# A graph and mixture-of-experts kernel: GpSimd fills 400 two-byte numbers behind each unconditional row gather

**Trace summary.** The page is one execution under the profiler, slowest core; times in us unless marked ns, Lnnn a source line. Parts: engine busy times, 40 slices in busy tenths (PEclk is TensorE's granted clock), DMA queues, the critical chain, the costliest instruction groups (busy, mean ns, idle before and its releaser), DMA issues.

```text
span 2643.3 us, 26543 instructions
## 1 busy us (share of the span) xinstructions
PE 1373.6 (52%) x6717; PEld 1074.6 (41%) x6717; DVE 1264.1 (48%) x2568; ACT 772.2 (29%) x2841; POOL 1156.4 (44%) x1213
## 2 busy tenths in 40 slices
PE   6997300254554445544544555545454545454577
PEld 2443100143444334444434445444343444444465
DVE  5341134345654355553445555445444454555573
ACT  3542110122323123332212333233222323333351
POOL 0546275746434554343545434443444444444400
PEclk9999655577877678777667877777777777777798
DMA  4645752423222222122222222222222222222200
GB/s 119 194 147 151 226 165 71 108 59 91 61 55 61 79 76 68 55 62 56 74 70 75 64 56 62 65 64 56 61 65 64 62 62 62 60 62 62 62 5 3
DMA packets 85962, 206.12 MB, mean 78 GB/s; under 512 B 31329, under 2 KB 43214, under 8 KB 81784
## 3 DMA queue, kind: packets, MB, share of 16 engines
q0 software_dynamic: 57360, 152.01, 21.6%
q10 hardware_dynamic: 9452, 33.82, 4.1%
q1 hardware_dynamic: 18980, 18.80, 2.7%
HBM read 164.02 MB, written 40.46 MB: 77 GB/s over the span
## 4 chain that ended last, share of the span: by engine, by line
another core or an unknown queue 30%; PE 18%; issue 17%; DVE 13%; ACT 7%; DVEq 2%; ACTq 1%; DMA 0%; POOL 0%; POOLq 0%
PE y_ps L1450 10%; PE hid_ps L1436 7%; DVE fold_ps L1028 4%; ACT rows L1356 4%; DVE rows L1024 3%; ACT hT L1346 3%; DVE xo L1197 1%; DVE rden L1013 1%; DVEq L966 1%; DVE fold_ps L1024 0%; DVEq L53 0%; DMA node_row<-node_tab,idx_st 0%; DVE er_hot L981 0%; PE zt_ps L1460 0%
## 5 line engine op out<-in xcount | busy, mean ns | idle before, releaser
L878 POOL DMA_INDIRECT rows<-table,idx_st x1008 | 964.2, 957 | 556.1 <-issue 308.2
L1450 PE MATMUL y_ps<-w,hT 128*128 128x256 f32 (+1 forms) x1920 | 564.9, 452 | 667.6 <-ACT hT L1346 473.2
L1450 PEld LDWEIGHTS y_ps<-w,hT 128*128 128x128 f32 (+1 forms) x1920 | 413.4, 224 | 776.4 <-ACT hT L1346 490.3
L1436 PE MATMUL hid_ps<-zT,w 128*128 128x128 f32 (+1 forms) x3840 | 540.7, 296 | 321.0 <-issue 320.7
L1436 PEld LDWEIGHTS hid_ps<-zT,w 128*128 128x128 f32 x3840 | 516.4, 211 | 355.6 <-issue 343.9
L1346 ACT ACTIVATE hT<-hid_ps,b1t 128x128 f32<-128x128 f32 (+1 forms) x960 | 269.8, 366 | 1300.8 <-remote 1050.8
L1028 DVE TENSOR_TENSOR fold_ps<-rows,fold_ps 128x780 f32<-128x780 f32 (+1 forms) x348 | 326.2, 937 | 53.1 <-remote 31.5
L1356 ACT ACTIVATE rows<-rows,ex 128x65 f32<-128x65 f32 x1320 | 328.8, 349 | 30.3 <-issue 28.3
L886 POOL DMA_INDIRECT out_dram<-xo,oid x30 | 29.9, 995 | 569.5 <-DVE oid L1203 536.9
L1197 DVE SCALAR_TENSOR_TENSOR xo<-y_ps,cw,xo 128x256 f32<-128x256 f32 (+1 forms) x240 | 115.9, 483 | 271.6 <-PE y_ps L1450 192.0
L586 PE MATMUL feat_ps<-wc,xnT 128*125 128x512 f32 x480 | 222.3, 607 | 14.5 <-issue 12.3
(11 more groups left out here) (185 smaller groups left out, 916.2 us busy)
## 6 DMA issues: line engine op xcount, KB each, us to landing
table<-stage ACTq DMA_DIRECT2D x30, 924.0 KB
rows<-table,idx_st POOLq DMA_INDIRECT x1008
w<-in_L_ffn_W_dram SPq DMA_DIRECT2D x16, 512.0 KB
node_tab<-x_all SPq DMA_DIRECT2D x3, 1120.0 KB
table<-stage ACTq DMA_DIRECT2D x30, 107.2 KB
x_all<-in_x_dram SPq DMA_DIRECT2D x2, 1120.0 KB
wc<-_L_gnn_conv_weights_dram ACTq DMA_DIRECT2D x2, 1024.0 KB, 9.4
x_all<-in_x_dram SPq DMA_DIRECT2D x2, 560.0 KB
```

The source lines that it names most:

```text
L878: q.indirect_dma_start(buf[:, k, :], None, table, bass.IndirectOffsetOnAxis(idx[:, col + k:col + k + 1], 0)).then_inc(landed, 16)
L1436: last = t.matmul(hid_ps[e % 2][:, m * P:m * P + n], w1[:, e, k, m * P:(m + 1) * P], zT[:, k, 0:n], start=(k == 0), stop=(k == KD - 1))
L1450: last = t.matmul(y_ps[p % 2][0:n, (e % 2) * D:(e % 2 + 1) * D], hT[e % 2][:, k, 0:n], w2[:, e, k, :], start=(k == 0), stop=(k == KH - 1))
```

**Timings so far.**

- time, median of 3 runs: 2637.93 us
- the profiled execution: its time, its span: 2645.0 us, 2643.3 us
- TensorE (PE) busy: 1373.6 us, 52%
- VectorE (DVE) busy: 1264.1 us, 48%
- GpSimd (POOL) busy: 1156.4 us, 44%
- ScalarE (ACT) busy: 772.2 us, 29%
- mean granted TensorE clock, of full speed: 0.754
- bytes moved, mean rate: 206.12 MB, 78 GB/s

**Task.**

```python
# graph layer, on xn = layernorm(x); edges come sorted by destination
feat_all = jnp.einsum('ni,rhid->rnhd', xn, conv_weights)      # 8 relations, 4 heads, 64 wide
feat_src_e = feat_all[edge_type, edge_src]                    # one row per edge
feat_dst_e = feat_all[edge_type, edge_dst]
el = jnp.sum(feat_src_e * attn_l[edge_type], axis=-1)
er = jnp.sum(feat_dst_e * attn_r[edge_type], axis=-1)
e  = leaky_relu(el + er, negative_slope=0.2)
ex = jnp.exp(e - segment_max(e, edge_dst)[edge_dst])
alpha = ex / segment_sum(ex, edge_dst)[edge_dst]
x = x + segment_sum(alpha[..., None] * feat_src_e, edge_dst).reshape(N, 256) + h_bias

# experts, on xf = layernorm(x)
probs = softmax(xf @ gate_w + gate_b)
cw = the two largest of probs, at their places, zero elsewhere
for e in range(8):
    acc += cw[:, e:e+1] * (gelu(xf @ W1[e] + b1[e]) @ W2[e] + b2[e])
x = x + acc
```

**Patch.** Behind each of the 28 unconditional row gathers of a window GpSimd writes zeros to 400 bf16 numbers per partition of a tile that nothing reads. The last fill of each set raises a semaphore, and GpSimd waits for it before the next set. In phase 1 a like fill follows each of the 30 gathers of edge lists.

```diff
+        spacer = dchunk[:].rearrange("p j e -> p (j e)")[:, 0:W * 200].bitcast(BF16).rearrange("p (w e) -> p w e", w=W)
...
                 g.indirect_dma_start(idx_all[:, w, :], None, edge_row.rearrange("(n o) -> n o", o=1),
                                      bass.IndirectOffsetOnAxis(rank_sb[:, w, 1:2].bitcast(U32), 0)
                                      ).then_inc(idx_in, 16)
+                g.memset(spacer[:, w, :], 0.0)
             pool.wait_ge(idx_in, 16 * W)
...
+    PAUSE = 400
+    spacer = sb("spacer", [P, SLOTS, PAUSE], BF16)
...
+    spaced = sem("spaced")
...
             for s in range(PAIRED):
+                after(pool, spaced, w * PAIRED + s)
                 if not isinstance(w, int) or w >= 2:
                     pool.wait_ge(freed, (w - 2) * PAIRED + (s + 1))
                     alone(pool, pool_passed)
                 lo = s * SLOTS
-                gather(rows[par], row_landed[par][s], idx_st[par], range(lo, lo + (HALF if s == 3 else SLOTS)))
+                for k in range(lo, lo + (HALF if s == 3 else SLOTS)):
+                    gather(rows[par], row_landed[par][s], idx_st[par], (k,))
+                    last = q.memset(spacer[:, k - lo, :], 0.0)
+                last.then_inc(spaced, 1)
```

**After the run.** The edit saved 19.0% of the run time.

The changed kernel takes 2135.53 us (median of 4 runs, 2134.36 to 2146.79) against 2638.89 us for the kernel before in the same series: a ratio of 0.8099, 95% interval 0.8073 to 0.8126. The profiled execution took 2145.1 us from first to last instruction, 498.2 us less than the 2643.3 us of before.

What follows compares the result with a forecast made beforehand. It took the gathers' delay of other engines, not GpSimd's work, to bound a window; from 2637.93 us, about 155 us saved over 29 windows and about 10 us paid in phase 1 gave 2490 us, range 2300 to 2720.

Steps and rivals of the forecast that it cites:

- GpSimd's gathers hold the other engines back, and GpSimd's own work does not bound a window: In windows of about 72 us, gathers delay other engines' instructions; GpSimd itself waits 15.04 us for the scatter.
- A fill takes 0.27 to 0.44 us, and a paced gather comes every 1.6 us: Fills of 400 numbers behind 28 of some 34 gathers add 10 us of GpSimd time a window, which its waits hold.
- Slower gathers of fewer bytes in phase 1 held nothing up: In phase 1, 31 gathers at 1.24 us each ran while TensorE stayed busy, issuing 413 instructions in 70 us.
- Phase 1 pays about 10 us: The 30 fills added in phase 1 cost about 10 us.
- Less than half of the relief comes, 5 to 6 us in each of 29 windows: Of some 28 us of slow issue per window, pacing saves 5 to 6 us, about 155 us over 29 windows.
- the bound of a fully relieved window: If pacing works, GpSimd's own 34 x 1.26 + 10 + 3 = 56 us, or VectorE's chain, bounds a window.
- The strongest way to the other side: Instructions trickle while gathers are in flight, however spaced; each window grows 10 us, about 2930 us; chance of slower 0.30.
- The prediction read the trickle as instructions that arrive late: During a window's gathers TensorE starts one instruction every 1.4 us, because the stream of gathers keeps instructions back.

**Why the prediction had the direction right and the size wrong.**

The main cause of the 19% is that the gathers no longer follow each other faster than every 1.40 us. Before, GpSimd issued a row gather every 1.25 us in unbroken streams, mostly of 28 to 38; in most streams TensorE and ScalarE began to start only one instruction in 1.4 us, or none, some 10 us into the stream, VectorE some 20 us into it, and this lasted until 4.9 us (behind 28 gathers) to 6.4 us (behind 38) after its end. With a fill behind each gather the step is 1.56 us and most of the stall is gone: the unexplained idle time ahead of the first expert matmuls fell from 320.7 to 2.3 us, and a window from 75.7 to 58.0 us. That it is the time between neighbouring gathers was shown from four sides. Fills of 8 numbers, which leave the step at 1.26 us, took 2607.58 us; fills of 200, with a step of 1.40 us, took 2186.13 us; fills of 400 in one partition, with a step of 1.54 us, took 2116.50 us; and the same 400-number fills put behind the 28th gather of a window in one piece took 2561.91 us. The kernel before took 2630.66 to 2645.38 us beside these. Where each gather's 1.40 us is spent was not found.

The prediction was 2490 us, between 2300 and 2720; measured were 2135.53 us. Point by point:

- **GpSimd's gathers hold the other engines back, and GpSimd's own work does not bound a window: right for the kernel before.** GpSimd took on 377.1 us of fills behind its row gathers and the kernel became 503 us faster.
- **A fill takes 0.27 to 0.44 us, and a paced gather comes every 1.6 us: right** (0.449 and 1.56 us). The added 0.31 us is less than the fill, since the gap ahead of the gather shrank from 0.30 to 0.16 us.
- **Slower gathers of fewer bytes in phase 1 held nothing up: right as a sign, and half of its reading falls.** Those came every 1.53 us with 99 KB. With row gathers of half the bytes at the old step the kernel took 2649.36 us, so it was their step and not their bytes. Phase 1 of the kernel before could have told this too, for behind those gathers come 30 of only 33 KB at a step of 1.25 us. Towards the end of that stream TensorE was busy for 2.71 of 10 us; in the changed kernel, with a fill behind each, it was busy for 8.67 us of the same stretch. The rows, before and after, have the columns of the stretches above:

```profile
246.00:256.00 10.00, 2.71 (x8) 0.87 (x6) 0.00 (x0) 0.59 (x1) 7.56 (x9) 0.96 0.15 26
```

```profile
246.00:256.00 10.00, 8.67 (x28) 4.21 (x26) 0.00 (x0) 4.16 (x11) 9.02 (x14) 1.00 0.50 150
```

- **Phase 1 pays about 10 us: 14.0 us measured.**
- **Less than half of the relief comes, 5 to 6 us in each of 29 windows: this is the step that failed, the term that was mis-sized.** It measured 17.7 us. The prediction had worked out the bound of a fully relieved window, 56 us by GpSimd's own work, and the measured one is 58.0. Taken whole, that term gives 29 x (72 - 56) = 464 us with the 72 us at which the prediction put a window, and a time of about 2180 us; with the 75.7 us that a window took in the mean it gives 571 us and about 2080 us. The measured 2135.53 us lies between the two. The cut to less than half rested on no row. It stood for doubt about whether pacing works at all, and such doubt belongs in the chances: nearly the whole gain comes between steps of 1.26 and 1.40 us, the planned step lay above both, and so the middle between the two outcomes was among the less likely times.
- **The strongest way to the other side, that instructions trickle however the gathers are spaced, 2930 us: did not happen.** Rows of the trace before could have told it apart: the others recovered 6.4 us after a stream of 38 gathers and 4.9 us after one of 28, 0.15 us more for each gather, and started one instruction in 1.40 us while a gather came every 1.25 us. Both point to 1.40 us as the step that is borne, and the planned step of 1.6 us lies above it. This was read behind the result, and fills of 200 numbers, at a step of 1.40 us, then bore it out with 2186.13 us.

What now bounds a window is mostly GpSimd. It waits 11.5 us in all for freed rows where it waited 223.1, and 82.8 us for the scatter's data where it waited 536.9. Its conditional gathers have no fill, and where many of them run together the stall comes back: the changed kernel issued six row gathers with no fill between them, the scatter and the node gather behind them, and after that VectorE stood for 12.43 us, although the gathers of the next window came with fills by then. By the estimate of 1.40 us a gather, these eight transfers leave about 8 x 0.15 = 1.2 us to clear, and each step of 1.56 us takes 0.16 us back, so that it takes some 12 us. The rows are from its timeline:

```profile
1254.58 0.94 POOL L883 DMA_INDIRECT rows<-table,idx_st  x1 [0.30 <-issue]
...
1260.83 0.99 POOL L891 DMA_INDIRECT out_dram<-xo,oid  x1 [0.30 <-issue]
...
1262.12 0.97 POOL L900 DMA_INDIRECT node_row<-node_tab,idx_st  x1 [0.30 <-issue]
...
1276.44 0.42 DVE L1198 TENSOR_TENSOR xo<-xo,zt_ps 128x256 f32<-128x256 f32 x1 [12.43 <-remote]
```

Whether fills there too would bring more was not tried. Fills of 200 numbers, at a step of 1.40 us, did not do quite as well (2186.13 us): with them some early windows, which have many conditional gathers, still took long, up to 95.0 us where the changed kernel took 74.0.

Where the gathers pile up stays open. The prediction read the trickle as instructions that arrive late. That fits in so far as TensorE, ScalarE and VectorE all suffer and each goes on for a while first, but the trace has no late transfer to show for it. The view of DMA queues of the kernel before, in 21 us of trickle, has gathers alone and nothing of the queues that the profile calls "instruction". From 1496.5 to 1539 us, in which the stall ran on and ended (ScalarE went on at 1530.62), there is no such packet either. The row of the 21 us:

```profile
q0 software_dynamic: 796, 2.22, 39.7%
```

The Trainium skill, page DMA: Bandwidth & Descriptors, section Queues, rings and completion order, says that each DMA engine goes round between the queues that have work, packet by packet. No run here shows such a turn as the cause: gathers with half the bytes and two thirds of the packets stalled the others just as long.

**What to carry to other kernels.**

If several engines at once start single instructions at a constant spacing, with "issue" or "remote" as the only reason, while GpSimd issues indirect DMAs back to back, compare that spacing with GpSimd's step. If the step is shorter, stretch the step of each gather by the difference (here from 1.25 to at least 1.40 us), not that of each group of gathers; a fill in one partition is enough. And when a mechanism either works or doesn't, predict one of the two outcomes at full size, and put the doubt in the chances.

**What the runs showed of the hardware that was not expected.**

- A stream of gathers from GpSimd slows the other engines by its rate, not by its bytes (rows and completions per gather were not varied): at 56 GB/s (2649.36 us) as at 106 GB/s (2645.38 us for the kernel before), with the DMA engines busy by 26% and 40%.
- The effect shows some 10 us into a stream on TensorE and ScalarE and some 20 us into it on VectorE, and it needs time to clear, 4.9 us after 28 gathers and 6.4 us after 38.
- A small fill behind a gather is partly free: one of 8 numbers (0.124 us) left the median step at 1.26 us, since the gap ahead of the next gather shrank from 0.30 to 0.19 us.
- A fill of 400 numbers took 0.449 us in 128 partitions and 0.423 us in one.
- The granted TensorE clock was 0.62 in the stalled stretch of before, in which TensorE was busy for 2.77 of 21 us, and 0.84 in the paced one; over the whole span it rose from 0.754 to 0.806, and the busy time of the same matmuls fell from 1373.6 to 1307.0 us.
